# A graph kernel whose turned one-hot is compared directly by VectorE instead of being transposed, with two loads on another queue

### What is the reference?

```python
h = relu(layernorm(x))
for l in range(2):
    Qh, Kh, Vh = ((h @ w).reshape(n, 4, 16) for w in (wq, wk, wv))
    Eh = (edge_attr @ we).reshape(-1, 4, 16)
    s = sum(Kh[src] * Qh[dst] * Eh, axis=-1, keepdims=True) / sqrt(16)
    score = exp(clip(s, -5, 5))
    wV = segment_sum(Vh[src] * score, dst)
    Z = segment_sum(score, dst)
    h1 = layer_norm(h + (wV / (Z + 1e-6)).reshape(n, 64) @ wo + bo, g1, be1)
    ffn = relu(h1 @ w1 + b1) @ w2 + b2
    h = layer_norm(h1 + ffn, g2, be2)
return x + h
```

### What was edited?

- VectorE now makes the turned one-hot itself. ScalarE's queue loads the 1024 target numbers of a group, broadcast to 80 partitions, as a tile of 32-bit integers (`dst_t`); each partition is compared with its own node number (`row_id`). The transposes on TensorE and their copy by ScalarE are gone.
- The one-hot for the sums is written as float32 at once, so the widening copy by ScalarE is gone too. It has two buffers instead of four and is made for the present group, not for two groups ahead.
- The loads of the query window and of the finished sums move from SyncE's queue to ScalarE's. Window starts are read into ScalarE's registers once a pass from a small list instead of once a group.
- At the end of a layer the last group is worked on its 3 real tiles of 8, and the second norm of the item before the last is put behind the first norm of the last item.
- `sums` is set to zero by one transfer from a smaller tile of zeros, instead of four.

```diff
         kv = sb("kv", [P, RING, TILES, 2 * D])
         attr = sb("attr", [2 * D, RING, GE // 2])
         q_win = sb("q_win", [WIN, 2, D])
-        onehot = sb("onehot", [P, RING, TILES, WIN], BF16)
+        dst_t = sb("dst_t", [WIN, 2, TILES * P], I32)
         onehot_t = sb("onehot_t", [WIN, 2, TILES, P])
         carry_onehot = sb("carry_onehot", [WIN, RING, WIN])
...
             def zero_sums(l):
-                part = S_ROWS // ZERO_FILLS
-                for k in range(ZERO_FILLS):
-                    sp.dma_start(sums[l][k * part:(k + 1) * part, :].rearrange("(p r) c -> p (r c)", p=P),
-                                 zeros[:]).then_inc(sums_zeroed[l], 16)
+                rows = sums[l].rearrange("(p k r) c -> p k (r c)", p=P, k=ZERO_REPEATS)
+                sp.dma_start(rows, zeros[:].unsqueeze(1).to_broadcast([P, ZERO_REPEATS, S_ROWS // P * SW // ZERO_REPEATS]))\
+                    .then_inc(sums_zeroed[l], 16)
...
-            def load_pass(l, t, j, first_round=False, last_round=False, fetch=True):
-                i = ROUND * t + j
-                _, firsts = nc.values_load_multi_w_load_instructions(
-                    base_all[0:1, bass.ds(RING * i, RING)], engines=[mybir.EngineType.SP], min_val=0, max_val=NP_ - 1,
-                    skip_runtime_bounds_check_because="a group's first target is a node, so below N")
-                def load_window(s):
-                    sp.wait_ge(query_spread, done(l * GROUPS + 4 * i + s - 2))
-                    sp.dma_start(q_win[:, s % 2, :], q_table[l][bass.ds(firsts[s], WIN), :]).then_inc(q_win_loaded[s % 2], 16)
-                start = first_round and j == 0
-                if start:
-                    load_window(0)
-                    load_window(1)
+            def fetch_pass(l, t, j, first_round=False, last_round=False):
                 for s in range(RING):
-                    if not (start and s < 2):
-                        load_window(s)
-                    if s == 0 and not (first_round and j < LAG):
-                        load_nsum(l, i - LAG, l * GROUPS + 4 * i - 2)
-                    if fetch:
-                        fetch_rows(l, t, j, s, first_round, last_round)
...
                 last.then_inc(kvq_projected, 1)
-            def turn_onehot(s, n):
-                pe.wait_ge(onehot_built, done(n))
-                pe.wait_ge(onehot_t_ready, done(n - 1))
-                for t in range(TILES):
-                    last = pe.transpose(t_bank[:, t, :], onehot[:, s % RING, t, :], ident_b[:])
-                last.then_inc(onehot_turned, 1)
...
-            def spread_query(l, i, s, n):
+            def spread_query(l, i, s, n, tiles=TILES):
                 pe.wait_ge(onehot_t_ready, done(n))
                 pe.wait_ge(q_win_loaded[s % 2], 16 * (2 * (l * ITERS + i) + s // 2 + 1))
                 pe.wait_ge(query_used, done(n - 1))
-                for t in range(TILES):
+                for t in range(tiles):
                     last = pe.matmul(q_bank[:, t, :], onehot_t[:, s % 2, t, :], q_win[:, s % 2, :], start=True, stop=True)
                 last.then_inc(query_spread, 1)
-            def sum_group(s, n):
+            def sum_group(s, n, tiles=TILES):
                 pe.wait_ge(carry_onehot_built, done(n))
                 pe.wait_ge(carry_ready, done(n - 1))
                 pe.matmul(acc, carry_onehot[:, s % RING, :], carry[:, (s - 1) % 2, :], start=True, stop=False)
-                pe.wait_ge(onehot_widened, done(n))
+                pe.wait_ge(onehot_built, done(n))
                 pe.wait_ge(msg_ready, done(n))
-                for t in range(TILES):
+                for t in range(tiles):
                     last = pe.matmul(acc, onehot_f[:, s % 2, t, :], msg[:, s % 2, t, :],
-                                     start=False, stop=(t == TILES - 1))
+                                     start=False, stop=(t == tiles - 1))
                 last.then_inc(group_summed, 1)
...
                         b = m - 1
                         wb = PAIR if first else w
                         if not edges and first:
-                            sum_group(RING - 1, (l + 1) * GROUPS - 1)
+                            sum_group(RING - 1, (l + 1) * GROUPS - 1, LAST_TILES)
+                            turn_h1(b, PAIR)
+                            pe.wait_ge(h1_t_ready, done(b))
+                            turn_attn(m, w)
+                            project_hidden(l, b, PAIR)
+                            project_attn(l, m, m - 2, w)
+                            project_ffn(l, b, PAIR)
+                            return
                         for s in range(RING):
                             n = l * GROUPS + 4 * i + s
                             if edges:
...
                 act.wait_ge(h2_ready, done(m))
                 act.dma_start(out[:, bass.ds(j * PAIR, w), :], x_all[:, bass.ds(j * PAIR, w), :]).then_inc(out_stored, 16)
-            def copy_onehot_t(s, n):
-                act.wait_ge(onehot_turned, done(n))
-                nc.scalar.copy(onehot_t[:, s % 2], t_bank[:]).then_inc(onehot_t_ready, 1)
-            def exp_scores(s, n):
+            def store_item(l, j, m, w):
+                if l + 1 < L:
+                    store_kvq(l, j, m, w)
+                else:
+                    store_out(j, m, w)
+            def exp_scores(s, n, tiles=TILES):
                 act.wait_ge(clip_ready, done(n))
                 act.wait_ge(group_summed, done(n - 2))
-                nc.scalar.activation(msg[:, s % 2, :, D:SW], clip[:].rearrange("p (t h) -> p t h", h=H), ACT.Exp,
-                                     scale=DH ** -0.5).then_inc(score_ready, 1)
-            def widen_onehot(s, n):
-                act.wait_ge(onehot_built, done(n))
-                act.wait_ge(group_summed, done(n - 2))
-                nc.scalar.copy(onehot_f[:, s % 2], onehot[:, s % RING]).then_inc(onehot_widened, 1)
-            def write_sums(l, g, s, n, first_write=False):
+                nc.scalar.activation(msg[:, s % 2, 0:tiles, D:SW], clip[:, 0:tiles * H].rearrange("p (t h) -> p t h", h=H),
+                                     ACT.Exp, scale=DH ** -0.5).then_inc(score_ready, 1)
+            def load_targets(g, s, n):
+                act.wait_ge(onehot_t_ready, done(n - 2))
+                act.dma_start(dst_t[:, s % 2], dst_rows[bass.ds(g, 1), :].rearrange("a e -> (a e)").partition_broadcast(WIN))\
+                    .then_inc(dst_t_loaded[s % 2], 16)
+            def load_firsts(i):
+                _, firsts = nc.values_load_multi_w_load_instructions(
+                    firsts_all[0:1, bass.ds(i * FIRSTS, FIRSTS - 1)], engines=[mybir.EngineType.Activation],
+                    min_val=0, max_val=NP_ - 1,
+                    skip_runtime_bounds_check_because="a group's first target is a node, so below N")
+                return firsts
+            def write_sums(l, first, s, n, first_write=False):
                 act.wait_ge(group_summed, done(n))
                 nc.scalar.copy(carry[:, s % 2, :], acc).then_inc(carry_ready, 1)
-                _, (first,) = nc.values_load_multi_w_load_instructions(
-                    base_all[0:1, bass.ds(g, 1)], engines=[mybir.EngineType.Activation], min_val=0, max_val=NP_ - 1,
-                    skip_runtime_bounds_check_because="a group's first target is a node, so below N")
                 if first_write:
                     act.wait_ge(sums_zeroed[l], 16 * ZERO_FILLS)
                 act.wait_ge(sums_written, 16 * (n + 1))
                 act.wait_ge(carry_ready, done(n))
                 act.dma_start(sums[l][bass.ds(first, WIN), :], carry[:, s % 2, :]).then_inc(sums_written, 16)
+            def load_window(l, first, s, n):
+                act.wait_ge(query_spread, done(n - 2))
+                act.dma_start(q_win[:, s % 2, :], q_table[l][bass.ds(first, WIN), :]).then_inc(q_win_loaded[s % 2], 16)
+            def load_nsum(l, j, written, w=PAIR):
+                act.wait_ge(sums_written, 16 * (written + 1))
+                act.wait_ge(attn_ready, done(l * ITEMS + j - 1))
+                act.dma_start(nsum[:, 0:w], window_rows(sums[l], j * PAIR, w)).then_inc(nsum_loaded, 16)
...
+                            return
                         for s in range(RING):
                             n = l * GROUPS + 4 * i + s
+                            here = LAST_TILES if last and s == RING - 1 else TILES
+                            ending = last and s == RING - 1
                             if edges:
-                                copy_onehot_t(s + 1, n + 1)
-                                if fetch:
+                                act.wait_ge(query_spread, done(n))
+                                if not (last and s >= 2):
+                                    load_window(l, firsts[s + 3], s, n + 2)
+                                load_targets(4 * i + s + 3, s + 3, n + 3)
+                                if first and s == 0:
```

(130 more changed lines are left out.)

112 lines of the change are left out of this document (59 added, 53 removed).

### What does the profiler show before the change?

One profiled execution on the slowest core, in us unless ns is written; L12 is line 12 of the kernel. 1 busy time (PEld: TensorE's weight loads), 2 busy tenths in 40 slices (PEclk: granted clock), 3 DMA queues, 4 the chain that ended last, 5 costly groups with the idle time before them and its releaser, 6 DMA issues.

```text
span 4023.7 us, 96402 instructions
## 1 busy us (share of the span) xinstructions
PE 3066.2 (76%) x21566; PEld 2929.8 (73%) x21566; DVE 2471.6 (61%) x8703; ACT 1005.1 (25%) x2034; POOL 2901.3 (72%) x3060
## 2 busy tenths in 40 slices
PE   6777777777788877777867787787878777787886
PEld 5776776777777767767857676777768777777775
DVE  5466666656566666666744666666665656666666
ACT  4222222222222222222312222222222222222222
POOL 2777777777777777777747777777777777777773
PEclk8777777777777677777756767667676777767677
DMA  7334333333333333333323333333333333333332
GB/s 217 88 91 123 93 86 95 89 91 89 92 91 91 89 95 88 92 93 93 96 53 87 89 90 89 87 91 86 89 91 85 91 85 91 88 88 87 91 88 63
DMA packets 341925, 371.54 MB, mean 92 GB/s; under 512 B 198273, under 2 KB 240386, under 8 KB 341346
## 3 DMA queue, kind: packets, MB, share of 16 engines
q0 software_dynamic: 97472, 199.82, 18.9%
q10 hardware_dynamic: 132288, 126.30, 11.4%
q1 hardware_dynamic: 111714, 41.55, 4.1%
HBM read 329.27 MB, written 38.07 MB: 91 GB/s over the span
## 4 chain that ended last, share of the span: by engine, by line
SPq 73%; issue 18%; PE 4%; DVE 3%; DMA 1%; ACT 0%; ACTq 0%; DVEq 0%
SPq L419 51%; SPq L409 16%; SPq L463 4%; SPq L458 1%; PE q_bank L683 1%; SPq L482 1%; PE e_bank L674 1%; PE acc_bank L693 1%; DMA q_win<-q_table 0%; PE t_bank L667 0%; SPq L462 0%; DMA sums<-carry 0%; PE e_bank L712 0%; PE hid_bank L635 0%; DMA q_table<-msg 0%
## 5 line engine op out<-in xcount | busy, mean ns | idle before, releaser
L559 POOL DMA_INDIRECT kv<-kv_table,src_slot x3046 | 2896.9, 951 | 1060.1 <-issue 1051.7
L683 PE MATMUL q_bank<-q_win,onehot_t 80*128 80x64 f32 x6272 | 1108.8, 351 | 650.0 <-issue 382.6
L683 PEld LDWEIGHTS q_bank<-q_win,onehot_t 80*128 80x128 f32 x6272 | 1052.7, 262 | 722.2 <-issue 621.4
L674 PE MATMUL e_bank<-we_sb,attr 128*128 128x128 f32 x3136 | 710.4, 399 | 139.9 <-DVE prod L1316 125.4
L674 PEld LDWEIGHTS e_bank<-we_sb,attr 128*128 128x128 f32 x3136 | 635.2, 299 | 154.7 <-issue 153.7
L874 ACT CAST onehot_t<-t_bank 80x1024 f32<-80x1024 bf16 x393 | 396.2, 1008 | 1368.7 <-PE t_bank L667 1311.5
L693 PE MATMUL acc_bank<-msg,onehot_f 128*80 128x68 f32 x6272 | 659.8, 273 | 0.8 <-ACT onehot_f L885 0.8
L1328 DVE TENSOR_TENSOR prod<-prod,q_bank 128x512 f32<-128x512 f32 x392 | 269.5, 687 | 628.6 <-PE q_bank L683 624.1
L693 PEld LDWEIGHTS acc_bank<-msg,onehot_f 128*80 128x80 f32 x6272 | 635.5, 191 | 1.0 <-ACT onehot_f L885 1.0
L1351 DVE TENSOR_TENSOR msg<-kv,msg 128x192 f32<-128x192 f32 (+2 forms) x1176 | 319.7, 327 | 261.8 <-ACT msg L879 261.2
L1316 DVE TENSOR_TENSOR prod<-kv,e_bank 128x512 f32<-128x512 f32 (+1 forms) x392 | 262.7, 670 | 295.0 <-DMA kv<-kv_table,src_slot 232.5
(11 more groups left out here) (133 smaller groups left out, 2148.4 us busy)
## 6 DMA issues: line engine op xcount, KB each, us to landing
sp_kv<-kv_table SPq DMA_DIRECT2D x8192, 0.5 KB
attr<-in_edge_attr_t ACTq DMA_DIRECT2D x396, 256.0 KB
kv<-kv_table,src_slot POOLq DMA_INDIRECT x3046
act_kv<-kv_table ACTq DMA_DIRECT2D x2048, 0.5 KB
sums<-carry ACTq DMA_DIRECT2D x392, 21.2 KB
q_win<-q_table SPq DMA_DIRECT2D x392, 20.0 KB
sums<-zeros SPq DMA_DIRECT2D x8, 850.0 KB, 6.9
nsum<-sums SPq DMA_DIRECT2D x94, 68.0 KB
```

The source lines that it names most:

```text
L559: nc.gpsimd.indirect_dma_start(out=kv[:, s, t, :], out_offset=None, in_=kv_table[l][:, :], in_offset=bass.IndirectOffsetOnAxis(ap=src_slot ...
L674: last = pe.matmul(e_bank[:, t::TILES // 2, :], attr[:, s, t * P:(t + 1) * P], we_sb[:, l, :], start=True, stop=True)
L683: last = pe.matmul(q_bank[:, t, :], onehot_t[:, s % 2, t, :], q_win[:, s % 2, :], start=True, stop=True)
```

### How long did it take before?

| what | value |
|---|---|
| median of 3 runs | 4025.0 us (4019.87 to 4026.68) |
| profiled execution | 4025.55 us, span 4023.7 us |
| PE (TensorE matmul) busy | 3066.2 us, 76% |
| DVE (VectorE) busy | 2471.6 us, 61% |
| ACT (ScalarE) busy | 1005.1 us, 25% |
| POOL (GpSimd) busy | 2901.3 us, 72% |
| PE transposes of the one-hot, L667 | 355.4 us, 281 ns each |
| ACT copies of the turned one-hot, L874, and of the widened one, L885 | 396.2 us and 284.1 us |
| mean granted TensorE clock | 0.715 |
| DMA over the span | 371.54 MB, 92 GB/s |

### Did it help?

Change in run time: +0.79%.

The changed kernel takes 4055.69 us as the median of 4 runs (4054.86 to 4060.51), beside 4025.84 us for the kernel before in the same comparison. The ratio is 1.0079, with a 95% interval of 1.0062 to 1.0097: it is slower by about 30 us. The forecast was 3994 us.

A forecast was written before the change was run, and what follows sets the result against it. GpSimd's gathers were taken to bound the edge loop; 4025 us less 20 us in the loop and 11 us at the layer ends gave 3994 us, range 3965 to 4085 us.

The forecast's parts named there:

- Which engine sets the pace: Edge loop: GpSimd sets the pace, a gather starting every 1.25 us; 3046 of them take about 3808 us.
- What the unloading wins in the loop: Edge loop: unloading SyncE's queue, the transposes and ScalarE's copies wins only the rest beside the gathers, about 20 us.
- What the layer ends win: Each layer end: last group's work about 3 us less, last item's first norm about 1.8 us earlier; 11 us for two.
- The length of the new comparison: VectorE, each group: comparing 1024 elements takes between 0.7 and 1.3 us, which VectorE, 61% busy, can hold.
- the strongest way to the other side: Edge loop: the long comparison stretches gathers 0.21 us in each of 392 groups, 82 us, about 4076 us; slower: chance 0.30.

### Why was the prediction wrong?

**Which engine sets the pace: right.** The prediction took GpSimd's chain of 3046 gathers, one each 1.25 us, as the bound, against the chain of waits, which put 73% on SyncE's queue. With the queue unloaded, ScalarE's busy time down from 1005 to 342 us and the transposes gone from TensorE, the kernel was 30 us slower, and the gathers became 69% of the chain.

**What the unloading wins in the loop, 20 us: of the right size, somewhat too small.** The idle time between the gathers, outside the layer boundary, fell by about 28 us. The runs don't tell how much of it each part gave: with only one more comparison in the kernel before, and nothing unloaded, 29 us of idle time went as well, because the gathers had become slower than the queue beside them. That the change removes these waits without slower gathers is seen where the comparison was given another form: 1027 us of idle time beside 1060 before, at a total of 3993.8 us.

**What the layer ends win, 5 to 6 us each, 11 us in all: right in the sum, not in its halves.** The pause of the gathers at the boundary went from 53.0 to 50.0 us, less than forecast, and the stretch behind the last gather from 49.8 to 42.9 us, more than forecast, 10 us together.

**The length of the new comparison, estimated at 0.7 to 1.3 us: right,** 0.77 us, and VectorE had room for it: 68% busy, with 708 us of waiting for gathered rows.

**What the comparison does to the gathers: the step that failed.** That the long comparison holds up the gathers beside it was named as the strongest way to the other side, at 0.21 us a group or 82 us, but it stood in the sum at nothing, with a chance of 0.30 for a slower kernel. It is the main cause of the measured slowdown: the gathers' busy time grew from 2896.9 to 2966.0 us, 69 us, which turns a gain of about 40 us into a loss of 30. That 82 us came near is partly luck: the 0.21 us were the longest stretch of the kernel before, not a mean, while the comparison costs a gather anything from nothing to 0.52 us, 0.18 us in the mean. Four runs show that this is the comparison's doing:

- With the comparison's result multiplied by a column of ones from PSUM, so that it reads one SBUF and one PSUM source, it takes 1.27 us instead of 0.77, the mean gather falls from 974 to 955 ns, and the kernel takes 3993.8 us instead of 4055.7, faster than before by 0.8% (ratio 0.9917, 0.9901 to 0.9934). That is the time that had been forecast for the change itself, though by some luck: its gathers are still 13 us slower in all than before (2910.0 beside 2896.9 us), which the larger gain in idle time makes up. The edit changed the form of the instruction along with the place of the operand, and no run takes the two apart.
- With the load of targets cut from 320 KB to 4 KB a group, so that 79 of the 80 partitions compare old numbers, the gathers stay at 976 ns and the time at 4057.7 us: the 127 MB of traffic cost nothing.
- With one such comparison a group added to the kernel before, and its result unused, the gathers go from 951 to 979 ns and the time from 4024.7 to 4080.8 us.
- With the comparison issued as two halves, the stretch of the gathers beside it falls from 69.6 to 33.2 us and the time to 4030.0 us.

The lower granted clock of TensorE (0.630 instead of 0.715) is not the cause: at 0.639 the kernel whose comparison reads PSUM took 3993.8 us, and at 0.708 the one with a comparison added 4080.8 us.

The trace of the changed kernel and the run with two halves tell how it acts. A gather of 0.94 us is held at one of two points, at its start or 0.12 us before its end, until the one instruction that is running has ended: by the recorded times, all 314 gathers beside a comparison that take 0.97 us or more end 0.82 or 0.12 us after its end. So a comparison of 0.75 us that begins 0.3 to 0.5 us into a gather lengthens it by 303 ns in the mean, one that begins 0.9 to 1.1 us after its start lengthens the next by 368 ns, and one that begins just as a gather does is over before the second point and costs nothing. That is 177 ns for each of the 394 comparisons, or 70 us. With two halves, 106 gathers ended so after the first one and thus got in between the two.

The Trainium skill has this as a rule, in "SBUF — State Buffer", section "Who interferes with whom": VectorE and GpSimd share a pair of SBUF ports as an exclusive lock. The Trainium skill's "VectorE: DVE Perf Modes", section "What auto-detection actually checks", gives the condition: the mode of two ports is taken if a single source and the destination are in SBUF, with outermost dimensions that are both even or equal. By that rule the PSUM operand frees the gathers, and the run in which one was read agrees: 0.77 us against 1.27 us for the same 1024 elements, and 974 against 955 ns for the gathers. The Trainium skill says, in the section on who interferes with whom, that whoever issues first has the pair for the whole instruction and the other fully blocks. For the comparison the trace agrees, as held gathers go on only at its end. For the gather it agrees in part: a comparison that begins 0.5 to 0.65 us into a gather waits (0.92 us in the median instead of 0.75), but one that begins at 0.7 to 0.9 us neither waits (0.75 us) nor lengthens that gather (-1 ns in the mean), so a gather doesn't hold the ports for its whole 0.94 us.

Lying in SBUF on both sides is not enough for an instruction to hold gathers: a reduction of that kind, 0.68 us long in every group of the kernel before, left a gather in which it began 0.3 to 0.5 us in, where a comparison costs 303 ns, 1 ns longer in the mean.

Could the page of before have shown it? The longest gather of 1155 ns beside a median of 945 ns said that something already touched the gathers, 18 us in all. It could not say how much a comparison would do: the kernel's instructions of this form were short (227 ns in the median for 128 elements), and its long reduction held nothing. The change added one comparison of 770 ns in each group, beside the engine that sets the pace.

### What carries over to other kernels?

Where GpSimd issues gathers back to back and sets the pace, the cost of an instruction on VectorE is not its own busy time but what it does to the gathers beside it: here an instruction that was 0.50 us longer made the kernel 62 us faster, in a form that reads one operand from PSUM. Look in the trace for gathers that end at a fixed time after an instruction of VectorE (here 0.12 or 0.82 us); for a long instruction of such a form ask whether it can read one operand from PSUM, and if not, whether it can be cut into shorter ones. And when a rival's price can be worked out from the same rows as the forecast, 82 us against 31, it belongs in the sum at its likelihood, not in a sentence behind it.

### What did the runs show of the hardware that was not expected?

- The stretch depends on the moment, not only on the overlap: between 0 ns and 425 ns in the mean (comparisons that begin 1.0 to 1.1 us after the start of a gather, 25 of them) for the same pair of instructions. The comparison waits too, where it begins 0.5 to 0.65 us into a gather: 0.92 instead of 0.75 us.
- The messages' products, with two SBUF sources, hold gathers as well: where three followed each other without a gap, one gather took 1.70 us instead of 0.94 and ended 0.82 us after the last of them. Such places are rare (17 gathers of 1.25 us or more in the run whose comparison read PSUM).
- Issuing 512 elements twice instead of 1024 once cost VectorE 57 us of busy time and gave the kernel 26 us back.
